# Attention stacks loaded from parts that are stored per batch and half

## What was changed

`qk_parts` is laid out as [Q or K, batch, half of the heads, part, 64 channels, 256 tokens]. K's parts are held in reverse order in kq (low part first), so that runs of three, two and one parts make the stack of either. The columns of Q and K and the rotation tables are permuted so that within a half the channels are ordered by dim, then by head. A chunk is stored by four DMAs for Q and four for K, and a batch's stacks are loaded by 12 DMAs, each of whole rows of 4 KB. In stage D the load of one batch follows the store of every second chunk.

```diff
--- before.py
+++ after.py
@@ -37,8 +37,7 @@
 LN_EPS, RMS_EPS = 1e-5, 1e-6
 SCALE = float(D) ** -0.5
 
-Q_PART = (0, 0, 0, 1, 1, 2)
-K_PART = (0, 1, 2, 0, 1, 0)
+RUNS = ((0, 3, 0), (3, 2, 1), (5, 1, 2))
 HALF = P // 2
 SROWS = 6 * D
 TROWS = SROWS + 2
@@ -156,7 +155,7 @@
                  w_router, w_up, w_down, ident_in, rope_in, mask_in, pick_in, before_in, block_in, code_in, out):
     x_tiles = x_in.rearrange("(n p) c -> p n c", p=P)
 
-    qk_dram = nc.dram_tensor("qk_parts", [2, 3, P, TOK], BF16, kind="Internal").ap()
+    qk_dram = nc.dram_tensor("qk_parts", [2, B, 2, 3, HALF, T], BF16, kind="Internal").ap()
 
 
     sorted_rows = [nc.dram_tensor(f"sorted_rows{g}", [GB * P, ROW], F32, kind="Internal").ap()
@@ -313,8 +312,8 @@
         s_rem, s_lo = signal("s_rem", 2), signal("s_lo", 2)
         s_tap = signal("s_tap")
         s_v = signal("s_v")
-        s_st = Lanes([sem(f"s_st{u}") for u in range(2)], 32)
-        s_ldst = Lanes([sem(f"s_ldst{u}") for u in range(LANES)], 16 * 24)
+        s_st = Lanes([sem(f"s_st{u}") for u in range(2)], 128)
+        s_ldst = Lanes([sem(f"s_ldst{u}") for u in range(LANES)], 16 * 12)
         s_mrow = Lanes([sem(f"s_mrow{u}") for u in range(LANES)], 64)
         s_S = signal("s_S", NS)
         s_max = signal("s_max", NS)
@@ -379,8 +378,11 @@
 
                 for n in range(2):
                     sp.wait_ge(s_lo.sem, s_lo.done(c, n + 1))
-                    sp.dma_start(qk_dram[n, :, :, ds(c * CH, CH)].rearrange("a p t -> p a t"),
-                                 kq[:, u, n, :, :]).then_inc(s_st.sems[u], 16)
+                    for k in range(SPC):
+                        for r in range(2):
+                            sp.dma_start(qk_dram[n, c * SPC + k, r, :, :, :].rearrange("a p t -> p a t"),
+                                         kq[HALF * r:HALF * (r + 1), u, n, :, k * T:(k + 1) * T])\
+                              .then_inc(s_st.sems[u], 16)
 
 
             sp.wait_ge(prep_pool, 3)
@@ -394,25 +396,25 @@
 
                 if not isinstance(b, int) or b >= LANES:
                     sp.wait_ge(s_ST.sem, s_ST.done(b - LANES))
-                for n, (dst, split) in enumerate(((QS, Q_PART), (KS, K_PART))):
-                    for k, part in enumerate(split):
-                        for r in range(2):
-                            sp.dma_start(
-                                dst[HALF * r + D * k:HALF * r + D * (k + 1), u, :, :],
-                                qk_dram[n, part, HALF * r:HALF * (r + 1), ds(b * T, T)]
-                                .rearrange("(h d) t -> d h t", d=D),
-                            ).then_inc(s_ldst.sems[u], 16)
+                for n, stack in enumerate((QS, KS)):
+                    for r in range(2):
+                        for k, count, skip in RUNS:
+                            part = n * skip
+                            rows = qk_dram[n, ds(b, 1), r, part:part + count, :, :]
+                            sp.dma_start(stack[HALF * r + D * k:HALF * r + D * (k + count), u, :, :],
+                                         rows.rearrange("o a (d h) t -> (o a d) (h t)", h=HP))\
+                              .then_inc(s_ldst.sems[u], 16)
 
             def first_stacks(c, u, turn):
 
-                if c * SPC >= LANES:
+                if c % 2:
                     return
                 if c == 0:
                     sp.wait_ge(prep_pool, N_POOL)
                     sp.wait_ge(zeroed, 32 * GROUPS_G)
-                s_st.wait_done(sp, u, turn)
-                for b in range(c * SPC, (c + 1) * SPC):
-                    load_stack(b, b % LANES, b // LANES)
+                for k in range(2):
+                    s_st.wait_done(sp, k, c // 4)
+                load_stack(c // 2, c // 2, 0)
 
             def other_stacks(b, u, turn):
                 if not isinstance(b, int) or b >= LANES:
@@ -427,7 +429,7 @@
                         sp.dma_start(QS[row_:row_ + 1, u, :, :], mp[HP * r:HP * (r + 1), u, k, :])\
                           .then_inc(s_mrow.sems[u], 16)
 
-            dense([("D", 3, store_parts), ("D", 4, first_stacks)])
+            dense([("D", 3, store_parts), ("D", 5, first_stacks)])
 
             for u in range(2):
                 s_st.wait_done(sp, u, NCH // 2 - 1)
@@ -501,7 +503,7 @@
                 s_st.wait_freed(pool, u, turn)
                 for n in range(2):
                     pool.wait_ge(s_hi.sem, s_hi.done(c, n + 3))
-                    pool.tensor_tensor(kq[:, u, n, 2, :], rem[:, n, :], kq[:, u, n, 1, :], ALU.subtract)\
+                    pool.tensor_tensor(kq[:, u, n, 2 - 2 * n, :], rem[:, n, :], kq[:, u, n, 1, :], ALU.subtract)\
                         .then_inc(s_lo.sem, 1)
 
             def keep(stage):
@@ -675,7 +677,7 @@
                 s_st.wait_freed(act, u, turn)
                 for n in range(2):
                     act.wait_ge(s_full.sem, s_full.done(c, n + 1))
-                    nc.scalar.copy(kq[:, u, n, 0, :], full[:, n, :]).then_inc(s_hi.sem, 1)
+                    nc.scalar.copy(kq[:, u, n, 2 * n, :], full[:, n, :]).then_inc(s_hi.sem, 1)
                 for n in range(2):
                     act.wait_ge(s_rem.sem, s_rem.done(c, n + 1))
                     nc.scalar.copy(kq[:, u, n, 1, :], rem[:, n, :]).then_inc(s_hi.sem, 1)
@@ -960,7 +962,7 @@
                 def part(c, u, turn):
                     dve.wait_ge(s_hi.sem, s_hi.done(c, n + 1))
                     dve.wait_ge(s_lo.sem, s_lo.done(c - 1, n + 1))
-                    dve.tensor_tensor(rem[:, n, :], full[:, n, :], kq[:, u, n, 0, :], ALU.subtract)\
+                    dve.tensor_tensor(rem[:, n, :], full[:, n, :], kq[:, u, n, 2 * n, :], ALU.subtract)\
                         .then_inc(s_rem.sem, 1)
                 return part
 
@@ -1393,6 +1395,7 @@
 
     turned = np.arange(C).reshape(H, 2, D // 2)[:, ::-1].reshape(-1)
     wq, wk, wv = (g[F + "attn_w"][:, k * C:(k + 1) * C] for k in range(3))
+    by_dim = np.arange(C).reshape(2, HP, D).transpose(0, 2, 1).reshape(-1)
     columns = [g["L0_attn_w_norm"], g["L0_attn_lambda_log"], g[L1 + "time_mix_k"], g[L1 + "time_mix_v"],
                g[L1 + "time_mix_r"], g[L1 + "time_decay"], g[L1 + "time_first"], g[L1 + "ln_w"], g[L1 + "ln_b"],
                g[F + "ln1_w"], g[F + "ln1_b"], g[F + "ln2_w"], g[F + "ln2_b"],
@@ -1402,7 +1405,7 @@
     angle = np.arange(T, dtype=np.float32)[:, None] * freq[None, :]
     angle = np.concatenate([angle, angle], 1).T
     sign = np.where(np.arange(D) < D // 2, -1.0, 1.0)[:, None]
-    rope = np.stack([np.tile(np.cos(angle), (H, 1)), np.tile(np.sin(angle) * sign, (H, 1))], 1).astype(np.float32)
+    rope = np.stack([np.tile(np.cos(angle), (H, 1)), np.tile(np.sin(angle) * sign, (H, 1))], 1).astype(np.float32)[by_dim]
     q, k = np.arange(P)[:, None], np.arange(P)[None, :]
     before = (q < k).astype(np.float32)
     mask = np.stack([np.where(k > q, -1e30, 0.0), np.where(q > k, -1e30, 0.0)], 1).astype(np.float32)
@@ -1412,7 +1415,7 @@
         "w_in": g["L0_attn_W_in"], "w_out": g["L0_attn_W_out"], "w_ffn": g["L0_ffn_weight"].T,
         "disha2": np.concatenate([g["L0_ffn_disha"], g["L0_ffn_disha"]], 0),
         "w_kvr": np.concatenate([g[L1 + "Wk"].T, g[L1 + "Wv"].T, g[L1 + "Wr"].T], 1), "w_o": g[L1 + "Wo"].T,
-        "w_qk": np.concatenate([wq, wq[:, turned], wk, wk[:, turned]], 1), "w_v": wv, "w_proj": g[F + "proj_w"],
+        "w_qk": np.concatenate([w[:, order[by_dim]] for w in (wq, wk) for order in (np.arange(C), turned)], 1), "w_v": wv, "w_proj": g[F + "proj_w"],
         "w_router": g[F + "router_w"], "w_up": g[F + "expert_wv"].transpose(1, 0, 2).reshape(C, E * 2 * FF),
         "w_down": g[F + "expert_proj"].reshape(E, FB, P, C).transpose(2, 0, 1, 3).reshape(P, E * FF),
         "ident": np.eye(P, dtype=np.float32), "rope": rope, "mask": mask,
```

## The computation

```python
x = x + _L0_attn_ref(_layernorm(x), ...)      # stage A
x = x + _L0_ffn_ref(_layernorm(x), ...)       # stage B
x = x + _L1_attn_ref(_layernorm(x), ...)      # stage C
# _L1_ffn_ref, with B=16, T=256, C=128, n_head=16, D=8:
h = conv3(_layernorm(x))
q, k, v = split(h @ attn_w)
q = q * cos + _rotate_half(q) * sin
k = k * cos + _rotate_half(k) * sin
scores = einsum('bqhd,bkhd->bhqk', q, k) / sqrt(D)
p = softmax(where(causal, scores, -1e30))
x = x + einsum('bhqk,bkhd->bqhd', p, v).reshape(B, T, C) @ proj_w
x = x + _moe(_layernorm(x), ...)              # 4 experts, one for each token
```

## The kernel as it stood

| | |
|---|---|
| time, median of 3 runs | 721.02 us (716.08 to 721.87) |
| the profiled execution | 727.55 us, span 725.8 us |
| busy share of the span | PE 74%, DVE 59%, ACT 41%, POOL 38% |
| chain that ended last, by engine | PE 32%, SPq 21%, issue 19%, DVE 13% |
| chain, by line | SPq L400 (stack loads) 17%, SPq L427 (row moves) 4% |
| stage D with its last stores | about 206 to 281 us |
| starts of the low-part subtractions in it (POOL L504) | 212.50, 221.14, 229.77, 238.42, 249.91, 265.58, 272.72, 278.80 us |
| attention | about 279 to 510 us |
| 282 to 310 us | PE busy 27.98 of 28.00 us, granted clock 0.50 |
| 394 to 434 us | PE busy 36.60 of 40.00 us (91%), DVE 29.17, granted clock 1.00 |
| stack loads | 192 + 192 DMA issues of 32.0 KB |

### Profiler output for the unedited kernel

One profiled execution on the slowest core, in us unless ns is written; L12 is line 12 of the kernel. 1 busy time (PEld: TensorE's weight loads), 2 busy tenths in 40 slices (PEclk: granted clock), 3 DMA queues, 4 the chain that ended last, 5 costly groups with the idle time before them and its releaser, 6 DMA issues.

```text
span 725.8 us, 12924 instructions
## 1 busy us (share of the span) xinstructions
PE 538.3 (74%) x3786; PEld 308.2 (42%) x3787; DVE 427.5 (59%) x1149; ACT 300.8 (41%) x489; POOL 278.5 (38%) x320
## 2 busy tenths in 40 slices
PE   0766354775566648998798998998683699999994
PEld 0433253343333323344344444443573456656663
DVE  4677688899687537766577776772547322222221
ACT  0654224561335422245455555557221244444441
POOL 1332702453257734133333343346206346632222
PEclk9888667797979766579899999999955699999998
DMA  7000420000013442012222222201302323221100
GB/s 205 0 0 1 187 90 0 1 0 1 0 45 99 126 166 89 3 44 56 57 60 56 66 64 56 65 15 32 146 0 77 106 66 90 70 82 49 52 29 9
DMA packets 51017, 42.83 MB, mean 59 GB/s; under 512 B 6799, under 2 KB 48402, under 8 KB 50208
## 3 DMA queue, kind: packets, MB, share of 16 engines
q1 hardware_dynamic: 45632, 34.40, 15.4%
q0 software_dynamic: 2752, 6.32, 2.5%
q10 hardware_dynamic: 2592, 1.61, 0.8%
HBM read 24.44 MB, written 17.99 MB: 58 GB/s over the span
## 4 chain that ended last, share of the span: by engine, by line
PE 32%; SPq 21%; issue 19%; DVE 13%; POOL 7%; ACT 5%; DVEq 2%; DMA 2%; POOLq 0%; ACTq 0%
SPq L400 17%; PE ps L1344 10%; PE ps L1360 4%; SPq L427 4%; PE ps L1198 3%; PE ps L1132 2%; ACT stack_k L754 2%; POOL XN L514 2%; PE ps L1314 2%; PE ps L1250 2%; DVE mix L916 2%; DVE bn L782 2%; DVE xs L842 2%; PE ps L1218 2%; DVEq L860 1%
## 5 line engine op out<-in xcount | busy, mean ns | idle before, releaser
L984 DVE TENSOR_REDUCE M<-ps 128x2 f32<-128x512 f32 (+1 forms) x192 | 126.0, 684 | 57.1 <-PE ps L1198 55.2
L722 ACT ACTIVATE Pt<-ps 128x1024 f32<-128x1024 f32 x96 | 98.1, 1025 | 90.4 <-PE ps L1206 90.3
L539 POOL TENSOR_SCALAR_AFFINE_SELECT Pt<-Pt 128x512 f32<-128x512 f32 (+1 forms) x96 | 75.5, 787 | 143.7 <-ACT Pt L722 143.7
L1087 DVE TENSOR_TENSOR gv<-tr,ps 128x512 f32<-128x512 f32 x38 | 26.1, 687 | 103.3 <-ACT tr L760 103.3
L1344 PE MATMUL ps<-stack_q,stack_k 128*128 x152 | 76.8, 629 | 10.9 <-ACT stack_k L754 10.9
L1198 PE MATMUL ps<-stack_k,stack_q 48*128 48x256 bf16 (+1 forms) x512 | 83.1, 268 | 0.0
L1206 PE MATMUL ps<-stack_q,stack_k 50*128 50x128 bf16 (+1 forms) x512 | 73.9, 256 | 0.0
L1119 PE MATMUL ps<-ident,xs 128*128 128x128 f32 x128 | 24.4, 323 | 63.4 <-DVE xs L842 58.9
L581 POOL DMA_INDIRECT out<-stack_k x38 | 37.5, 987 | 83.9 <-DVE stack_k L1097 83.0
L1250 PE MATMUL ps<-Pt,Vx 128*32 128x128 f32 (+1 forms) x1024 | 64.1, 346 | 4.2 <-ACT xs L713 3.2
L1167 PE MATMUL ps<-ga,W_qk 128*128 128x512 f32 x64 | 42.7, 829 | 30.5 <-DVE mix L953 26.5
(11 more groups left out here) (151 smaller groups left out, 1012.6 us busy)
## 6 DMA issues: line engine op xcount, KB each, us to landing
qk_parts<-Pt SPq DMA_DIRECT2D x16, 384.0 KB, 2.7
stack_q<-qk_parts SPq DMA_DIRECT2D x192, 32.0 KB
stack_k<-qk_parts SPq DMA_DIRECT2D x192, 32.0 KB
stack_k<-sorted_rows SPq DMA_DIRECT2D x38, 128.5 KB, 2.2
sorted_rows<-stack_q SPq DMA_DIRECT2D x2, 1285.0 KB, 9.2
sorted_rows<-stack_q SPq DMA_DIRECT2D x2, 1156.5 KB, 6.8
X<-in_x SPq DMA_DIRECT2D x8, 256.0 KB, 8.0
stack_q<-in_w_up SPq DMA_DIRECT2D x1, 2048.0 KB, 7.7
```

Of the source, the lines that this page charges most:

```text
L539: pool.affine_select(part, part, pattern=[[0, 2 * nh], [1, P]], compare_op=ALU.is_ge, fill=zero, base=0, channel_multiplier=-1).then_inc(s ...
L722: nc.scalar.activation(Pt[:, (NG * u + g) % PTS, :].rearrange("p (k n) -> p k n", k=2), ps[:, 2 + 2 * (g % 2):4 + 2 * (g % 2), :], ACT.Exp ...
L984: dve.tensor_reduce(to, src, AX_X, ALU.max).then_inc(s_max.sem, 1)
```

## Expected

SyncE's queue was taken to hold up the projection stage and attention, where TensorE then becomes the bound. 10 us from each plus 2 us from the clock gave 721 - 22 = 699 us, range 686 to 710 us.

## Measured

New time over old: 0.9719, so faster.

| | before | after |
|---|---|---|
| time, median of 4 runs | 721.44 us (716.08 to 727.9) | 700.68 us (696.62 to 701.53) |
| the profiled execution | 727.55 us, span 725.8 | 696.62 us, span 694.9 |
| ratio, after to before | | 0.9719, 95% interval 0.966 to 0.9778 |
| chain that ended last | SPq 21%, PE 32% | SPq 2%, PE 51% |

The change makes the kernel 20.8 us faster by the medians. The two profiled executions lie 30.9 us apart, because the one of before is among the slowest of its kernel and the one of after among the fastest of its own. So the traces tell where the time went, and the medians how much of it there is.

A forecast was written before the change was run, and what follows sets the result against it.

The forecast's parts named there:

- The queue sets the period of attention, and TensorE takes over: Attention: halved loads make TensorE, not SyncE's queue, the bound; period near 12.3 us, 8 to 11 us gained.
- The first loads stand in front of the stores: Projection stage: part stores wait behind 96 loads on SyncE's queue; spreading 48 loads between stores takes off about 10 us.
- The price of a store: Projection stage: 16 store and 12 load issues per chunk pair at 0.35 us each, about 10 us of queue in 17.
- An earlier return of the clock: Start of attention: the clock, 0.50 in the first 28 us after the stalled stage, may come back sooner, 2 us.
- The sum: Whole kernel: 10 + 10 us plus 2 us for the clock; 721 - 22 = 699 us.
- both main terms: The projection stage's stall and attention's shorter period, 10 us each in the forecast.
- The path to a slower end: Attention: half clock for some 30 us more, about 15 us, plus late 4 KB rows; about 728 us; chance of slower 0.02.

## Looking back

### Why the prediction was right

The prediction was 699 us, in a range of 686 to 710 us; the time is 700.68 us. The main cause of the outcome is the number of DMAs that SyncE's queue has to issue. With the loads of batches 4 to 15 cut back into 24 issues each, and all else of the change kept, the kernel takes 712.29 us, which is 11.6 us of the 20.8 us. With 12 loads for a batch kept and only the spreading of the first ones taken back, it takes 701.99 and, measured again, 701.45 us, nearly the whole gain. The other large part is the projection stage, where a stall of 11.6 us is gone by the trace: shorter bursts alone remove 5.5 us of it (66.3 to 60.8 us), their spreading the other 6.1 us.

**The queue sets the period of attention, and TensorE takes over: right, its size too small.** The forecast was a period near 12.3 us and 8 to 11 us in all. The period from one batch to the next went from 13.44 to 12.25 us on average, 13.2 us over 11 periods. What was forecast came from TensorE's recorded wait for the row moves (the four small DMAs that put a batch's maxima into its Q stack), 10.5 us in the trace before; it is now absent. The busy times over these 11 periods, before and after (PE first behind the length):

```profile
325.90:473.79 147.89, 132.90 (x1650) 63.39 (x1650) 103.41 (x219) 78.16 (x88) 56.96 (x89) 0.98 0.22 60
```
```profile
306.12:440.82 134.70, 129.84 (x1678) 63.16 (x1675) 104.64 (x222) 78.82 (x89) 57.12 (x88) 1.00 0.23 66
```

TensorE's idle time fell from 15.0 to 4.9 us, 10.1 us, and its busy time by 3.1 us for the same work. The granted clock tells why: it is 0.98 before and 1.00 after. Around the longest pause of the kernel before:

```profile
350.00:355.00 5.00, 5.00 (x69) 2.35 (x65) 4.30 (x9) 3.35 (x4) 2.57 (x5) 1.00 0.21 56
355.00:360.00 5.00, 1.58 (x11) 0.58 (x9) 0.12 (x1) 0.20 (x1) 1.09 (x1) 0.85 0.15 36
360.00:365.00 5.00, 5.00 (x43) 2.12 (x46) 3.63 (x9) 1.41 (x2) 0.63 (x1) 0.50 0.27 76
```

TensorE stood 3.42 us, up to 358.69 us, for a row move. In slices of 1 us the granted clock fell to 0.50, 1.2 GHz, at about 358.5 us and came back at about 365.3 us, so some 6.6 us of full work ran at half clock. That costs an estimated 3.3 us, about what the busy time fell by. The changed kernel has no such pause, and its clock is 1.00 from 313 us to 476 us. The page "TensorE: Matmul & The Clock Gate" of the Trainium skill, in its section "What's actually happening", says that a hardware monitor halves the array's clock by how busy it has been. By that rule a long wait is paid for twice, and these rows agree.

**The first loads stand in front of the stores: right in place and nearly in size.** The forecast took 10 us from the spacing of the low parts; the stage lost 11.6 us by the trace. With only the first loads spread, on the old layout with 24 loads for a batch, it became 12.3 us shorter, and the kernel took 712.51 us, beside 723.67 us.

**The price of a store: wrong.** The forecast reckoned 16 store issues and 12 load issues at 0.35 us for two chunks, about 10 us of queue. A store of the new shape takes 0.61 us at the median, so the queue has 9.8 us of stores and 4.5 us of loads in 17 us. It still fits, so the time did not suffer. With the new layout and its stores, but 24 loads for a batch and the first of them in bursts, it did: the projection stage took 9.5 us more than before, and the kernel 745.27 us.

**An earlier return of the clock, 2 us: wrong.** TensorE is granted 0.50 for 37.5 us at the start of attention before and for 41.0 us after. Removing the stall ahead of it brought the clock back no sooner; the 3.5 us more cost an estimated 1.7 us.

**The sum.** By the traces the two stages give 26.5 us, by the medians the kernel gains 20.8 us. The sum of 22 us came out close because both main terms were read low, while the profiled execution of before, at 727.55 us, was slower than its median. That these offset each other is luck. The two parts also aren't additive in time: the spreading gives 11.2 us on the old kernel and some 2 us beside short loads, which already shorten the burst from 17 to 9 us. By the traces it gives the stage 12.3 and 6.1 us.

**The path to a slower end: not seen.** It had half the clock for some 30 us more inside attention, priced at 15 us, and late loads with no size of their own, for 728 us together. From 313 us on, attention kept its full clock, with TensorE busy 96% of the steady part, and in the trace no engine waits for a load in rows of 4 KB.

On the cause itself the page "Perfetto Trace Analysis" of the Trainium skill, in its section "What 'DMA-bound' means", names a sequencer that is solid with DMA slices as one of the bounds, and says that for it large descriptors are what matter. The first half agrees with the queue's timeline of before. The second does not hold here: rows of 4 KB in place of 512 B left an issue at 0.277 us (0.278 before), and only fewer issues helped.

### What to carry to other kernels

When an issuing queue has no gap between one batch's DMAs and the next, count its issues, not its bytes: merge DMAs through the layout of the intermediate, and look at the issue time of every form that the new layout makes, since one that got cheaper can be paid for by one that got dearer. Where a burst of loads with slack stands in front of stores that free a buffer, move it first, since that alone gave 11 us here with no change of layout. Ask also what the loads cost in issues, since with half of them the same move gave only some 2 us. The wait that the profile names is a lower bound when the pause also costs TensorE its clock.

### What the runs showed of the hardware

- The queue's time for one DMA goes by form, not by bytes. A load of 8 rows of 4 KB takes 0.277 us, and the same 32 KB in 64 pieces of 512 B 0.278 us; one of 24 rows, 96 KB, took 0.30 and 0.32 us in the batch that begins at 398.92 us of the changed kernel. A store of 64 partitions with three pieces of 512 B each takes 0.612 us, and one of 128 partitions with three pieces of 1 KB 0.380 us, with four times the bytes. A row move of 4 KB takes 0.635 us.
- With the new layout, 24 loads for a batch and the first of them in bursts, the queue stood for 4.9 and 5.0 us at the turn of its loop with nothing recorded that it waits for, and two packets of the instruction queue q14 moved in each of these pauses. With the same loop behind first loads that are short and spread, it stood 1.5 and 0.7 us at two turns, and no such packet moved.
- After a pause of TensorE of 3.4 us the granted clock was 0.50 for about 6.8 us, with full work on both sides of it, and at the start of attention it was 0.50 for 37.5 to 41.0 us with TensorE busy nearly all of the time.
